# Graph layer on one core: one load for W_n, biases behind W_s, third rows stored by SyncE, z taken ahead of h, wide counts

**Profiler page.** How to read it: one execution, slowest core, us unless ns; L and a number is a source line. 1 busy time by engine, 2 the same in 40 slices (tenths; PEclk the granted TensorE clock), 3 DMA queues, 4 the chain that set the end, 5 groups by cost and what they waited for, 6 DMA issues and landing times.

```text
span 275.6 us, 3901 instructions
## 1 busy us (share of the span) xinstructions
PE 266.9 (97%) x1450; PEld 159.3 (58%) x1450; DVE 238.0 (86%) x411; ACT 172.2 (63%) x139; POOL 45.4 (16%) x101
## 2 busy tenths in 40 slices
PE   8799999979999999999999999999999999999994
PEld 7567668556687854444444444444444444478883
DVE  0688998779599999999789799988979999798986
ACT  3419589378597856767656566665756666585140
POOL 1187595021000111000020000012000000200000
PEclk9999999999999999999999999999999999999999
DMA  6995799928644899999999999999999999993132
GB/s 193 411 417 186 300 349 379 382 88 315 208 142 186 316 351 283 417 419 429 417 376 389 422 414 382 407 384 409 409 420 421 423 410 391 398 373 136 40 114 77
DMA packets 16779, 89.42 MB, mean 325 GB/s; under 512 B 2424, under 2 KB 2936, under 8 KB 8568
## 3 DMA queue, kind: packets, MB, share of 16 engines
q1 hardware_dynamic: 12920, 76.57, 70.8%
q0 software_dynamic: 3744, 12.60, 12.7%
q10 hardware_dynamic: 96, 0.01, 0.0%
HBM read 84.94 MB, written 4.23 MB: 324 GB/s over the span
## 4 chain that ended last, share of the span: by engine, by line
PE 78%; DVE 7%; DMA 7%; POOL 3%; issue 2%; ACT 1%; ACTq 1%; SPq 1%; DVEq 0%; POOLq 0%
PE bank L1016 59%; PE bank L995 7%; PE bank L978 6%; PE bank L963 5%; DMA mean_wide<-rows_dram 4%; DMA xs<-x_nat 3%; DVE moments L613 1%; POOL guess L371 1%; ACTq L520 1%; DVE w_all L812 1%; DVE w_all L805 1%; DVE h_t L679 1%; POOL var_eps L364 1%; PE bank L1047 1%; ACT parts L507 1%
## 5 line engine op out<-in xcount | busy, mean ns | idle before, releaser
L1016 PE MATMUL bank<-mask,ops 128*128 128x512 f16 (+1 forms) x896 | 171.1, 352 | 0.0
L539 ACT ACTIVATE mask<-raw,steep_bias 128x2048 f16<-128x2048 int32 x64 | 125.5, 1999 | 45.5 <-PE bank L1016 39.0
L1016 PEld LDWEIGHTS bank<-mask,ops 128*128 128x128 f16 x896 | 87.3, 98 | 82.1 <-issue 0.6
L716 DVE TENSOR_TENSOR mask<-mask 128x1024 f16<-128x1024 f16 x32 | 21.9, 686 | 6.4 <-ACT mask L539 6.4
L995 PE MATMUL bank<-mask,ops 128*128 128x256 f16 x224 | 25.3, 273 | 0.0
L995 PEld LDWEIGHTS bank<-mask,ops 128*128 128x128 f16 x224 | 21.9, 98 | 5.3 <-issue 2.9
L721 DVE TENSOR_TENSOR mask<-mask 128x1024 f16<-128x1024 f16 x32 | 22.1, 692 | 1.1
L719 DVE TENSOR_TENSOR mask<-mask 128x1024 f16<-128x1024 f16 x32 | 21.9, 684 | 0.0
L717 DVE TENSOR_TENSOR mask<-mask 128x1024 f16<-128x1024 f16 x32 | 21.9, 684 | 0.0
L471 POOL DMA_DIRECT2D out<-parts x12 | 6.6, 548 | 83.1 <-DVE parts L823 83.1
L978 PE MATMUL bank<-xs,w_all 128*128 128x512 f32 x40 | 18.2, 597 | 1.6 <-DVE xs L654 1.6
(11 more groups left out here) (125 smaller groups left out, 218.9 us busy)
## 6 DMA issues: line engine op xcount, KB each, us to landing
raw<-adj_t SPq DMA_DIRECT2D x64, 1024.0 KB, 8.4
parts<-x_t POOLq DMA_DIRECT2D x3, 1024.0 KB, 9.0
raw<-x_nat SPq DMA_DIRECT2D x5, 512.0 KB, 10.2
xs<-x_turned SPq DMA_DIRECT2D x5, 512.0 KB, 6.3
out<-parts POOLq DMA_DIRECT2D x8, 256.0 KB, 6.8
xs<-x_nat SPq DMA_DIRECT2D x3, 512.0 KB, 7.9
h_t<-rows_dram POOLq DMA_DIRECT2D x3, 512.0 KB, 8.7
h_t<-rd_dram POOLq DMA_DIRECT2D x3, 512.0 KB, 8.2
```

The costliest lines, as they stand in the source:

```text
L539: nc.scalar.activation(mask[:, u % RING, A11:A22 + 1, s * COLS:(s + 1) * COLS], raw[:, step % RAWS, :].rearrange("p (q n) -> p q n", q=4), ...
L716: nc.vector.tensor_tensor(m[:, S1], m[:, A21], m[:, A22], ALU.add).then_inc(s1_ready, 1)
L1016: last = nc.tensor.matmul(product_out(b, p), ops[:, o, t, part, :], mask[:, u % RING, slot, left:left + WIDTHS[b]], start=(t == 0 and part ...
```

**Starting point.**

| what | value |
|---|---|
| median of 3 runs | 275.67 us (275.61 to 276.02) |
| the profiled execution's own time | 277.38 us |
| span of the profiled execution | 275.6 us |
| TensorE matmul busy | 266.9 us (97%) |
| VectorE busy | 238.0 us (86%) |
| ScalarE busy | 172.2 us (63%) |
| GpSimd busy | 45.4 us (16%) |
| granted TensorE clock | full speed in all 40 slices |
| memory traffic | 89.42 MB, mean 325 GB/s |

**Computes.**

```python
def reference(x, adj, W_self, b_self, W_nb, b_nb, W_comb, b_comb):   # x 4096x256 f32, adj 4096x4096 int32
    h = relu(layernorm(x))                     # (h - mean) / sqrt(var + 1e-5), then max(., 0)
    mask = (adj > 0).astype(f32)
    deg = sum(mask, axis=1, keepdims=True)
    agg = mask @ h / max(deg, 1.0)
    self_f = h @ W_self + b_self
    nb_f = agg @ W_nb + b_nb
    out = concat([self_f, nb_f], -1) @ W_comb + b_comb
    return x + relu(out)
```

**Patch.**

- W_n and its half of W_comb come in one transfer of 4 KB per partition instead of two of 2 KB. The two values of b_comb per partition stand behind each row of W_s in memory; GpSimd copies them into `bias`, and the small transfer of b_comb is gone.
- The third batch of rows is stored by SyncE's queue, ahead of raw transfer 7, instead of by ScalarE's. In ScalarE's loop z of a group is taken, and its high part, before h of the next group is made.
- GpSimd sends for the reciprocal deviations of groups 0 and 1 right after the first means, into a place of their own (the staging area that W_n has left), and for those of groups 3 and 4 ahead of the third power operation.
- Counts are kept twice as wide: one addition of 128x2048 per unit, none in the first unit of a block, and one addition of the two halves in the last.
- The last block's degree matmuls stand two products earlier, and the addition of `comb(b, 2)` to product P4 of the last block moves from TensorE (an identity matmul) to VectorE (`combine_21`).

```diff
@@ -84,8 +84,7 @@
         mask = sb("mask", [P, RING, 8, 2 * COLS], F16)
         parts = sb("parts", [P, 2, 8, 2, P], F32)
         h_t = sb("h_t", [P, 2, KC, COLS], F32)
-        counts = sb("counts", [P, 2, COLS], F16)
-        counts_pair = sb("counts_pair", [P, 2, COLS], F16)
+        counts = sb("counts", [P, 2, 2 * COLS], F16)
         w_all = sb("w_all", [P, 2, KC, D], F32)
         moments = sb("moments", [P, GROUPS, 4, 6], F32)
         half_neg = sb("half_neg", [P, 4], F32)
@@ -113,18 +112,21 @@
         wn, ws = w_all[:, 0], w_all[:, 1]
 
         stage = mask[:, RING - 1, :, :].rearrange("p s n -> p (s n)").bitcast(F32)
-        near = stage[:, 0:1024].rearrange("p (c k n) -> p c k n", c=KC, k=2)
-        own_w = stage[:, 1024:2048]
+        near_w = stage[:, 0:1024]
+        near = near_w.rearrange("p (c k n) -> p c k n", c=KC, k=2)
+        own_w = stage[:, 1024:2050]
         wn_t = near[:, :, 0, :]
         wc_near = near[:, :, 1, :]
         ws_t = own_w[:, 0:512].rearrange("p (c n) -> p c n", c=KC)
         wc_own = own_w[:, 512:1024].rearrange("p (c n) -> p c n", c=KC)
+        own_bias = own_w[:, 1024:1026]
         abs_wn = stage[:, 2304:2816].rearrange("p (c n) -> p c n", c=KC)
         share_left = stage[:, 2816:2944]
         share = stage[:, 2944:3072]
         unscale = stage[:, 3072:3200]
         rescale = stage[:, 3200:3328]
         wn_first = stage[:, 3328:3840].rearrange("p (c n) -> p c n", c=KC)
+        rstd_early = stage[:, 0:1024].rearrange("p (g n) -> p g n", g=UNSCALED)
 
         def raw_half(step, i):
             return raw[:, step, i * 1024:(i + 1) * 1024].bitcast(F32)
@@ -182,7 +184,7 @@
             return h_t[:, g % 2] if g < LATE else xs[:, g, :].rearrange("p (c n) -> p c n", c=KC)
 
         def rstd_slot(g):
-            return g if g < UNSCALED else (g - LATE + 2) % 4
+            return (g - LATE + 2) % 4
 
         def product_out(b, p):
             if b == 0:
@@ -312,8 +314,7 @@
                     sp.dma_start(rows_dram[i, 0:n, 32 * k:32 * (k + 1)],
                                  rows[32 * k:32 * k + n, i, :]).then_inc(rows_stored[i], 16)
 
-            for c in range(KC):
-                sp.dma_start(near[:, c].rearrange("p k n -> p (k n)"), w_near[c]).then_inc(near_landed[c], 16)
+            sp.dma_start(near_w, w_near).then_inc(near_landed, 16)
             load_x(0)
             sp.dma_start(own_w, w_own).then_inc(own_landed, 16)
             for g in range(1, 6):
@@ -333,6 +334,8 @@
             load_raw(3)
             load_turned(7)
             for step in range(RAWS, 2 * UNITS):
+                if step == 7:
+                    store_rows(2, 12)
                 load_raw(step)
             for b in (BLOCKS - 2, BLOCKS - 1):
                 for k, (side, half) in enumerate(QUARTERS):
@@ -351,7 +354,7 @@
                 pool.wait_ge(mean_summed, g + 1)
                 return nc.gpsimd.tensor_scalar(shift[:, g, :], shift[:, g, :], -0.5, None, ALU.mult)
 
-            def chain_guess(j):
+            def chain_variance(j):
                 first_g, end_g = CHAINS[j]
                 n = end_g - first_g
                 pool.wait_ge(moments_ready, end_g)
@@ -367,6 +370,11 @@
                 nc.gpsimd.tensor_tensor(newton_a[:, g], guess[:, g], guess[:, g], ALU.mult).then_inc(between_ready, 1)
                 pool.wait_ge(between_ready, j + 1)
                 nc.gpsimd.tensor_tensor(var_eps[:, g], newton_a[:, g], var_eps[:, g], ALU.add).then_inc(var_ready, 1)
+
+            def chain_pow(j):
+                first_g, end_g = CHAINS[j]
+                n = end_g - first_g
+                g = slice(first_g, end_g)
                 pool.wait_ge(var_ready, j + 1)
                 nc.gpsimd.tensor_tensor(guess[:, g], var_eps[:, g],
                                         half_neg[:, :].rearrange("p (g q) -> p g q", g=1).broadcast_to([P, n, 4]),
@@ -403,7 +411,7 @@
             def spread_rstd(i, first_g, n):
                 slot = rstd_slot(first_g)
                 batch, row = rstd_place(first_g)
-                pool.dma_start(rstd_wide[:, slot:slot + n, :],
+                pool.dma_start(rstd_early if first_g < UNSCALED else rstd_wide[:, slot:slot + n, :],
                                rows_dram[batch, 4 * row:4 * (row + n)].rearrange("(o g q) n -> o g (q n)", o=1, q=4)
                                .broadcast_to([P, n, COLS])).then_inc(rstd_landed[i], 16)
 
@@ -419,33 +427,37 @@
             pool.wait_ge(first_zero, 1)
             nc.gpsimd.memset(first[0:1, :], 1.0).then_inc(first_ready, 1)
             pool.wait_ge(half_neg_ready, 1)
-            for g in range(UNSCALED):
-                mean_of(g)
-                mean_negated(g).then_inc(shift_ready, 1)
-            chain_guess(0)
+            mean_of(0)
+            mean_negated(0).then_inc(shift_ready, 1)
+            pool.wait_ge(own_landed, 16)
+            nc.gpsimd.tensor_copy(bias[:], own_bias).then_inc(bias_held, 1)
+            mean_of(1)
+            mean_negated(1).then_inc(shift_ready, 1)
+            chain_variance(0)
+            chain_pow(0)
             mean_of(2)
             mean_negated(2)
             chain_newton(0)
             shift_by(2)
-            chain_guess(1)
+            chain_variance(1)
+            chain_pow(1)
             pool.wait_ge(rows_stored[0], 64)
             spread_mean(3)
             spread_mean(4)
+            spread_rstd(3, 0, UNSCALED)
             chain_newton(1)
-            chain_guess(2)
+            chain_variance(2)
             pool.wait_ge(rows_stored[1], 64)
             pool.wait_ge(s_in_psum, 4)
             spread_rstd(0, 3, 2)
             spread_mean(5)
+            chain_pow(2)
             spread_mean(6)
-            pool.wait_ge(s_in_psum, 6)
-            spread_rstd(3, 0, 2)
             chain_newton(2)
             pool.wait_ge(rows_stored[2], 64)
-            pool.wait_ge(s_scaled, 2)
+            pool.wait_ge(s_in_psum, 6)
             spread_rstd(1, 5, 2)
             spread_mean(7)
-            pool.dma_start(bias[:], b_comb).then_inc(b_comb_landed, 16)
             pool.wait_ge(s_ready, 10)
             spread_rstd(2, 7, 1)
             pool.dma_start(rstd_wide[:, 3, :], b_row.broadcast_to([P, COLS])).then_inc(b_landed, 16)
@@ -514,12 +526,6 @@
                 act.wait_ge(mean_added, g - LATE + 1)
                 nc.scalar.activation(xs[:, g, :], xs[:, g, :], ACT.Relu, bias=zero_col[:, 0:1]).then_inc(late_h_ready, 1)
 
-            def store_rows(i, n):
-                act.wait_ge(rows_ready, i + 1)
-                for k in range(4):
-                    act.dma_start(rows_dram[i, 0:n, 32 * k:32 * (k + 1)],
-                                  rows[32 * k:32 * k + n, i, :]).then_inc(rows_stored[i], 16)
-
             def take_high(g):
                 act.wait_ge(t_ready, g + 1)
                 nc.scalar.copy(ops[:, :, 2 * g:2 * g + 2, 0, :], parts[:, g % 2, 0:7, :, :]).then_inc(high_ready, 1)
@@ -536,6 +542,8 @@
                 if u == RING - 1:
                     act.wait_ge(wn_ready, 1)
                     act.wait_ge(unscale_col_ready, 1)
+                    act.wait_ge(s_scaled, UNSCALED)
+                    act.wait_ge(bias_held, 1)
                 nc.scalar.activation(mask[:, u % RING, A11:A22 + 1, s * COLS:(s + 1) * COLS],
                                      raw[:, step % RAWS, :].rearrange("p (q n) -> p q n", q=4), ACT.Sigmoid,
                                      bias=steep_bias[:], scale=2 * STEEP).then_inc(converted, 1)
@@ -568,15 +576,15 @@
             for g in range(2, GROUPS):
                 take_z(g)
                 take_high(g - 1)
+                if LATE < g < GROUPS - 1:
+                    make_h(g + 1)
                 for step in CONVERSIONS[g]:
                     convert(step)
                 if g < LATE:
                     take_s(g, 0)
                     take_s(g, 1)
-                if g + 2 < GROUPS:
+                if g < LATE:
                     make_h(g + 2)
-                if g == LATE:
-                    store_rows(2, 12)
             take_high(GROUPS - 1)
             convert(8)
             convert(9)
@@ -658,7 +666,7 @@
                 dve.wait_ge(rstd_landed[3], 16)
                 dve.wait_ge(s_ready, 2 * g + 2)
                 s = xs[:, g, :].rearrange("p (h n) -> p h n", h=2)
-                nc.vector.tensor_tensor(s, s, rstd_wide[:, g:g + 1, :].broadcast_to([P, 2, COLS]),
+                nc.vector.tensor_tensor(s, s, rstd_early[:, g:g + 1, :].broadcast_to([P, 2, COLS]),
                                         ALU.mult).then_inc(s_scaled, 1)
 
             def make_bias():
@@ -670,7 +678,7 @@
                         op0=ALU.mult, op1=ALU.mult, accum_out=bias_sum[:, half:half + 1])
                 last.then_inc(bias_summed, 1)
                 dve.wait_ge(bias_summed, 1)
-                dve.wait_ge(b_comb_landed, 16)
+                dve.wait_ge(bias_held, 1)
```

(64 more changed lines are left out.)

**Estimate beforehand.** The prediction took TensorE's idle time at the start and around 61 us, and the tail after its last matmul, as the bound: 0.3 + 1.7 + 0.0 = 2.0 us off 275.67, so 273.7 us, 8 in 10 between 272.8 and 275.0.

**Effect.** Change in run time: -0.54%.

The changed kernel takes 274.3 us (median of 5 runs, 273.95 to 274.92); the kernel before takes 276.0 us (275.61 to 276.06) beside it. The ratio is 0.9946, with a 95% interval of 0.9929 to 0.9963: 1.5 us less by the ratio, between 1.0 and 2.0.

The account below looks back on a forecast made before the run.

Parts of the forecast that it names:

- the middle: Around 61 us: storing on SP's queue and taking z ahead of h, with earlier deviations, saves 1.7 us of TensorE waiting.
- the start: Before the first matmuls: one issue of W_n instead of two brings W_s and x forward, counted as 0.3 us.
- the tail: After TensorE's last matmul: VectorE's 0.50 us wait and the extra combination, about 0.42 us, cancel to 0.0 us.
- the three waits: TensorE's waits in the middle: 1.36 us at 61 us, 0.17 us at its next z, 0.20 us at s of group 4.
- The gap at 61 us: TensorE idles 1.36 us because ScalarE's 2.73 us of issues delay z of group 4; all of it was to go.
- the premise that the input sets the start: At the start TensorE waits 1.71 us for W_s, queued behind W_n's two issues; earlier transfers save 0.3 us.
- TensorE's saved matmul: In the tail: the 0.43 us matmul saved on TensorE does not matter, since VectorE is busy to the end.
- The danger named in the forecast: Last unit's count, 0.69 us later, holds degree matmuls and another late input fills the 61 us gap: 276.4 us; slower 0.06.

**Why the prediction was right.**

The forecast was 273.7 us (272.8 to 275.0) and faster; measured were 274.3 us and a ratio of 0.9946. In the traces the main cause of the gain is the middle, as forecast: between the first z and s of group 5 the changed kernel takes 46.16 us, against 48.56 us before, because TensorE no longer waits there. (z and s of a group are TensorE's products of h with the two folded weights.) But the way there was only partly right, and that the sum came out well is in part luck. Against the forecast the traces have the start 0.8 us worse (0.5 us lost instead of 0.3 gained), the middle 0.7 us better (2.4 instead of 1.7) and the tail 0.6 us better (0.6 instead of 0.0).

All of the middle's 2.40 us lie between z of group 4 and s of group 5. TensorE's starts before:

```profile
45.43 3.62 PE L963 MATMUL bank<-w_all,xs 128*128 128x256 f32 x16
49.25 3.70 PE L978 MATMUL bank<-xs,w_all 128*128 128x512 f32 x8 [0.20 <-DVE xs L654]
52.79 3.22 PE L995 MATMUL bank<-mask,ops 128*128 128x256 f16 x28
56.18 3.69 PE L963 MATMUL bank<-w_all,xs 128*128 128x256 f32 x16 [0.17 <-ACT parts L507]
```

and in the changed kernel:

```profile
45.95 3.62 PE L979 MATMUL bank<-w_all,xs 128*128 128x256 f32 x16
49.41 3.60 PE L994 MATMUL bank<-xs,w_all 128*128 128x512 f32 x8
52.84 3.22 PE L1011 MATMUL bank<-mask,ops 128*128 128x256 f16 x28
55.90 3.62 PE L979 MATMUL bank<-w_all,xs 128*128 128x256 f32 x16
```

s of group 5 follows at 61.23 us before, with a wait of 1.36 us, and at 59.35 us after: 15.80 us against 13.40. The forecast added up the three waits, 1.7 us, and so took the middle too small. From start to start each wait cost 0.16 to 0.24 us more than its idle time, since without a wait the next matmuls begin before the last ones end (z takes 3.62 us, and s begins 3.46 us behind its start); the last 0.11 us is s of group 4 itself.

**The middle was read as one wait with one cause, and it has several.** The forecast put the 1.36 us before s of group 5 down to ScalarE, which issued four stores for 2.73 us and so took z of group 4 at 55.02 us. The middle then took, in single executions:

| kernel | z of group 0 starts, us | s of group 5 starts, us | middle, us |
|---|---|---|---|
| before | 12.67 | 61.23 | 48.56 |
| before, with stores on SyncE and z ahead of h | 12.40 | 59.41 | 47.01 |
| before, with those and the third power behind the spreads | 11.36 | 59.08 | 47.72 |
| changed, with stores on ScalarE and h ahead of z | 13.21 | 60.07 | 46.86 |
| changed, with those and the third power ahead of the spreads | 12.36 | 59.95 | 47.59 |
| changed | 13.19 | 59.35 | 46.16 |

VectorE works its list in the order of the program, and TensorE's s of group 5 hangs on the end of that list. Three things have to be in time for it: z of group 4 (behind ScalarE's stores), the spread means and deviations of groups 3 to 5 (sent for behind a power operation of 2.37 us on GpSimd before), and the deviations of groups 0 and 1 (sent for last of all before). With one input late, part of the wait stays. Where the third was left late, VectorE stood still for 2.61 us and TensorE for 1.39 us, although ScalarE issued no stores there. And with ScalarE's stores put back in the changed kernel, TensorE waited only 0.5 us, since the mean behind which they queue came 1.0 us sooner. In the changed kernel, and in three more traces that keep all the middle's edits, the stretch is 46.16 or 46.17 us every time: it is then TensorE's own work, and no input sets it.

The last column must not be read as what each edit is worth. The waits end with transfers, and those came at much the same time of the execution whether z of group 0 had begun early or late: VectorE began on the late deviations of groups 0 and 1 at 52.77, 52.52 and 52.66 us in the first three rows. So a kernel that starts early waits longer and its middle looks worse. By the start of s of group 5 ScalarE's two edits alone, put into the kernel before, bring 1.82 us of the 1.88 us. What the third power's place gives is small: 0.57 us of waiting before s of group 4 in one pair of kernels and 0.23 us in the other. The second and third rows lack the early deviations of groups 0 and 1, the fourth and fifth have them. In the fifth row the mean came 0.9 us sooner than before although the power stood ahead of it again, so the power was not what had made it late; the early sending for groups 0 and 1 is the likely reason, but no run has it alone.

That the stores moved to SyncE cost nothing is as forecast: four issues of 1.53 us in all, with raw transfer 7 behind them, and TensorE never waited.

The part of the gain that the timing shows is smaller, 1.5 us in all (1.0 to 2.0). The gap at 61 us was read from an execution of 277.38 us, where the five that were timed beside the change took 275.61 to 276.06 us; how long a transfer is waited for varies from one trace to the next (the one of the tail below from 0 to 1.26 us). How large the gap is on average no single trace can show. The timings bear the forecast out only in part. The kernel before with ScalarE's two edits alone took 275.24 us against 276.18, a ratio of 0.9962 (0.9940 to 0.9985), which is clear of the noise. But the changed kernel with these two undone kept 0.9953 (0.9929 to 0.9976), and the kernel before with these two and the power's place had 0.9986 (0.9963 to 1.0008), no gain that can be told from none. So how the 1.5 us divides among the edits is not shown.

**The start was forecast to gain 0.3 us, and in the trace it lost 0.5 us.** The step that failed is the premise that the input sets the start. The input came earlier, by 2.1 us for x of group 0 and 1.3 us for group 1, more than the 0.43 us of one issue. But W_n in one piece landed at 4.58 us, where its first half had been there before the dummy matmuls that TensorE begins with ended (3.97 us). TensorE stood idle for 0.61 us, and then the eight matmuls that fold W_n took 3.75 us, 650 ns each in the mean, against 1.99 us, 392 ns each. TensorE, not the transfers, then set the first z. Two things speak for the idle stretch as the reason of the slow matmuls. In the four traces with one transfer and six dummies it was 0.4, 0.6, 0.6 and 0.7 us, and the fold took 3.14, 3.75, 3.78 and 3.78 us; in the four with two transfers there was none, and it took 1.99, 2.64, 2.81 and 2.86 us. With ten dummies and one transfer there was none either, and it took 2.24 us. So a slow stretch at the start also occurs without a gap, and its length varies. z of group 0 began at 12.36, 13.19, 13.21 and 13.33 us in the first four, and at 11.36, 12.40, 12.67 and 12.68 us in the second. The timing does not confirm that this costs time: with W_n in two transfers again the changed kernel took 275.52 us, a ratio of 0.9978 (0.9955 to 1.0002), slower than with one (0.9946).

The profile's granted clock reads 1.00 (2.4 GHz) in all these stretches and doesn't show it; the durations of like matmuls do. The Trainium skill, "TensorE: Matmul & The Clock Gate", section "What's actually happening", puts the two levels at 1.2 GHz for an idle TensorE and 2.4 GHz for a busy one, and says that the same kernel differs from run to run in how many matmuls it runs at the lower one; the spread here, 1.99 to 3.78 us for the same eight, agrees with that, and its warning in "Seeing it yourself", not to trust the clock records alone, agrees with the 1.00 beside 650 ns. That the lower clock is the reason is thus likely and not shown.

**The tail was forecast at 0.0 us, and gave 0.5 us where the reciprocal degrees came in time.** The forecast let a wait of 0.50 us for the degree sums and one more addition on VectorE cancel, and gave TensorE's saved matmul no effect. The step that failed is the size of the wait that goes. It was 0.42, 0.50 and 0.70 us in the three traces with the old counts and tail; with the wide counts and only the tail's edits undone VectorE waited 1.04 us, and that kernel's rest from s of group 5 on took 214.21 us against 213.75. That the counts' own changes (none in a block's first unit, 1.23 us for two of 0.69) let VectorE arrive earlier fits this, but no run shows it alone. The operation that the change adds to VectorE costs 0.52 us (the next quarter starts at 267.97 instead of 267.45). 1.04 less 0.52 is the 0.5 us. TensorE's saved matmul of 0.43 us is needed too: in the trace before and after alike the last quarter starts 0.1 us behind TensorE's last product, so both engines had to be done earlier, and in two more traces with the change's tail VectorE began the last quarter 0.2 us later than its own work would have let it, just behind that product.

**The danger named in the forecast, that the last count holds TensorE's earlier degree matmuls, is real, but small.** In two of the five traces with the change's tail the transfer of the reciprocal degrees came late (VectorE waited 0.86 and 1.26 us for it). There TensorE's early degree matmuls began about 0.1 and 0.33 us late, held by the last count, and the rest of the kernel from s of group 5 on took 214.4 and 214.7 us. In the three others, with waits of 0 to 0.33 us, it took 213.75, 213.75 and 213.85 us. The kernel before had the transfer late too in its trace (0.87 us, rest 214.37), as had the two other kernels with the old counts and tail (0.95 and 0.67 us, rest 214.19 and 214.32). So with the transfer late the new tail was no faster than the old one, and the 0.62 us between the two main traces may be in part the transfer's.

What stays open: how the 1.5 us divides among the edits on average, and why the kernel with two transfers of W_n, whose trace has the shortest span of all (272.6 us), was not faster when timed.

**What to carry to other kernels.**

A wait is worth what it measures only if nothing else is due at the same place: list every input of the engine that was late, in the order of its instructions, and ask when each would have come. Compare two traces by the time at which a stage ends as well as by its length: where a transfer ends the wait, an early start only makes the wait longer. And compare the time of the profiled execution with the timed ones before a gap is priced: the execution read here was 1.3 to 1.8 us slower than the timed ones; its gap alone was priced at 1.7 us, and the timing gave 1.5 us in all.

**What was not expected of the hardware.**

- Eight like matmuls (128x256, f32) took from 1.99 to 3.78 us at the start, differing from one execution to the next and longest behind an idle stretch of 0.6 to 0.7 us, under a granted clock that reads 1.00.
- A VectorE addition of 128x2048 f16 took 1225 ns, two of 128x1024 took 692 ns each: 0.16 us less for the pair, and VectorE's busy time fell by 4.0 us in all. The Trainium skill, "VectorE: DVE Perf Modes", in its section on the errata, says that an operation from SBUF pays a fixed latency per instruction; these two durations agree.
- Four small stores (1.5 KB each) took ScalarE's queue 2.73 us and SyncE's 1.53 us to issue; over all nine traces 2.37 to 2.73 us in the three with ScalarE and 1.53 to 1.79 us in the six with SyncE.
